# GpSimd's one-hot columns, bias additions and first gather in another order, and the first expert weights split during the last heads

### What is the reference?

```python
xn = layernorm(x)
# attention, 4 heads of 32 after the groups are summed, causal, softmax
y_att = softmax(mask(rope(xn @ Wq + bq) @ rope(xn @ Wk + bk).T / sqrt(32))) @ (xn @ Wv + bv) @ Wo + bo
# experts: softcapped gate, top 2 of 8, weights are the probabilities themselves
probs = softmax(30 * tanh(xn @ w_gate / 30)); top2 = top_k(probs, 2)
y_ffn = sum over e in top2 of (silu(xn @ w1[e]) * (xn @ w3[e])) @ w2[e] * probs[:, e]
x = x + y_att + y_ffn
# second layer: x + attention(layernorm(x)) + mlp(layernorm(x)) with ternary weights
```

### Which lines change?

Four things are reordered in the front. GpSimd adds the biases of 4 residual tiles instead of 8 before it makes columns, makes 12 columns, adds 4 more biases and makes the other 20. After the table is there, it adds 4 biases before the first gather and 4 after it (before: gather, then 8). ScalarE splits the first weight chunk's high part at step 13 (NH - 3) instead of 16, the second's at step 16 instead of 18. VectorE computes the low parts at the ends of steps 14 and 17 instead of 17 and 18. To make room in SBUF, the stacks of q and k, one buffer for three batches each, become three buffers each, and some buffers change places, so that w_hi0 and w_lo0 overlap only stacks whose heads are done. No operation is added or removed.

```diff
-        stack = {w: sb(st, w + "0_stack", [3 * HD, 3, HPG, SEQ], F32R) for w in "qk"}
+        stack = {"q": [None] * 3, "k": [None] * 3}
+        for w, n in (("q", 0), ("q", 1), ("q", 2), ("k", 1), ("k", 2), ("k", 0)):
+            stack[w][n] = sb(st, f"{w}0_stack{n}", [3 * HD, HPG, SEQ], F32R)
...
             eng.wait_ge(wo_in, 32)
-            for n in range(RB):
+            for n in range(RT):
                 bias_residual(n)
             eng.wait_ge(iota_done, IOTAS)
             eng.wait_ge(placed, 1)
-            place(0, TOPK * NT)
+            place(0, 3 * RT)
+            for n in range(RT, RB):
+                bias_residual(n)
+            place(3 * RT, TOPK * NT - 3 * RT)
             eng.wait_ge(placed, 2)
...
             eng.wait_ge(stack_in[BATCH - 1], 96)
+            for n in range(RB, RB + RT):
+                bias_residual(n)
             early["rows"](eng)
-            for n in range(RB, NT):
+            for n in range(RB + RT, NT):
                 bias_residual(n)
...
-                if s == NH:
+                if s == NH - 3:
+                    eng.wait_ge(s_done, 3 * HPG * LATE)
+                    early["split_hi"](eng, 0)
+                elif s == NH:
                     eng.wait_ge(s_done, 3 * NH)
-                    early["split_hi"](eng, 0)
+                    early["split_hi"](eng, 1)
                 elif s == NH + 2:
                     early["first_hi"](eng)
-                    early["split_hi"](eng, 1)
...
-                if s in (NH + 1, NH + 2):
-                    early["split_lo"](eng, s - NH - 1)
+                if s == NH - 2:
+                    early["split_lo"](eng, 0)
+                elif s == NH + 1:
+                    early["split_lo"](eng, 1)
...
         whi, wlo = [], []
+        xth = sb(st, "xs_hi", [P, KC, SLOTS], F32R)
+        xtl = sb(st, "xs_lo", [P, KC, SLOTS], F32R)
+        zero = sb(st, "zero", [P, SLOTS])
         for c in range(CH):
             whi.append(sb(st, f"w_hi{c}", [P, CHW], F32R))
```

More of the change, by code:

```diff
@@ L208, in front_stage @@
         sin_sb = sb(st, "sin_sb", [P, RT, HD])
-        fold = sb(st, "fold", [P, 2 * HD])
         logits = sb(st, "logits", [P, NT, EXPERTS])
@@ L277, in front_stage @@
         bo_rows = sb(st, "bo_rows", [P, D])
+        fold = sb(st, "fold", [P, 2 * HD])
         s_ps = ps(st, "s_ps_l0", [P, 2, SEQ])
@@ L509, in move @@
                     for n, s_ in enumerate(STACK[w]):
-                        eng.dma_start(stack[w][n * HD:(n + 1) * HD, b % 3].bitcast(F32),
+                        eng.dma_start(stack[w][b % 3][n * HD:(n + 1) * HD].bitcast(F32),
                                       moved[w][b][:, s_, :].rearrange("(j d) n -> d j n", d=HD)).then_inc(stack_in[b], 16)
@@ L1038, in scores @@
                 for i in tiles:
-                    eng.matmul(s_of(s, i), stack["q"][:, b % 3, j, i * P:(i + 1) * P], stack["k"][:, b % 3, j, 0:WIDTH[i]],
+                    eng.matmul(s_of(s, i), stack["q"][b % 3][:, j, i * P:(i + 1) * P], stack["k"][b % 3][:, j, 0:WIDTH[i]],
                                start=(i == tiles[0]), stop=False)
@@ L1161, in expert_stage @@
                 xidx = sb(st, "x_idx", [P, 2], I32)
-        xth = sb(st, "xs_hi", [P, KC, SLOTS], F32R)
-        xtl = sb(st, "xs_lo", [P, KC, SLOTS], F32R)
         sg = sb(st, "silu", [P, 2, CSUB * SLOTS])
@@ L1176, in expert_stage @@
         mean = sb(st, "abs_mean", [P, 2])
-        zero = sb(st, "zero", [P, SLOTS])
         abs_in = [sem(f"abs_in{q}") for q in range(2)]
```

### What does the profiler show before the change?

How to read it: one execution, slowest core, us unless ns; L and a number is a source line. 1 busy time by engine, 2 the same in 40 slices (tenths; PEclk the granted TensorE clock), 3 DMA queues, 4 the chain that set the end, 5 groups by cost and what they waited for, 6 DMA issues and landing times.

```text
span 1570.0 us, 25299 instructions
## 1 busy us (share of the span) xinstructions
PE 1442.5 (92%) x9172; PEld 1262.1 (80%) x9172; DVE 990.4 (63%) x1430; ACT 776.6 (49%) x1372; POOL 339.2 (22%) x349
## 2 busy tenths in 40 slices
PE   4878799799999999999999958899999999999997
PEld 4766689799999999999999946777777887877875
DVE  7578756466666666665666545654377667676674
ACT  3366455344444343434444335445476566565673
POOL 7624622176444333100000021220000000000000
PEclk9989899899999999999999979999999999999999
DMA  7754379766666676656566334553445354453531
GB/s 228 214 135 167 130 240 326 250 206 231 235 211 214 228 233 216 224 194 227 200 206 218 124 121 161 187 187 134 122 120 168 103 148 147 121 163 112 141 95 41
DMA packets 169160, 279.91 MB, mean 178 GB/s; under 512 B 10752, under 2 KB 94208, under 8 KB 167040
## 3 DMA queue, kind: packets, MB, share of 16 engines
q1 hardware_dynamic: 154096, 235.45, 46.7%
q0 software_dynamic: 9552, 33.04, 6.2%
q10 hardware_dynamic: 5440, 10.49, 1.8%
HBM read 218.64 MB, written 60.29 MB: 178 GB/s over the span
## 4 chain that ended last, share of the span: by engine, by line
PE 67%; DVE 12%; ACT 8%; DMA 5%; issue 4%; POOL 0%; SPq 0%; ACTq 0%; DVEq 0%; POOLq 0%
PE up L1463 26%; PE y_ps L1484 13%; PE pj_l L2193 11%; PE o_ps_l L2232 3%; PE t_ps_l L2223 3%; DMA x<-r_d 3%; PE mlp_ps L1803 2%; ACT p_l L2015 2%; DVE w_lo L1392 2%; PE hid_ps L1785 2%; PE s_ps_l L2213 2%; DMA w_raw<-in_L_ffn_w 1%; PE pj_l L1003 1%; DVE nmax_l L2096 1%; ACT w_hi L1335 1%
## 5 line engine op out<-in xcount | busy, mean ns | idle before, releaser
L1463 PE MATMUL up<-xs_hi,w_hi 128*128 128x256 f32 x1280 | 362.6, 283 | 10.9 <-DVE xs_lo L1397 6.0
L1463 PE MATMUL up<-xs_lo,w_hi 128*128 128x256 f32 x1280 | 361.5, 282 | 0.0
L1463 PE MATMUL up<-xs_hi,w_lo 128*128 128x256 f32 x1280 | 361.2, 282 | 0.0
L1392 DVE TENSOR_TENSOR w_lo<-w_raw,w_hi 128x3072 fp32r<-128x3072 f32 x80 | 277.1, 3464 | 115.5 <-ACT w_hi L1335 113.7
L1463 PEld LDWEIGHTS up<-xs_hi,w_hi 128*128 128x128 f32 x1280 | 244.5, 191 | 18.4 <-issue 7.4
L1463 PEld LDWEIGHTS up<-xs_lo,w_hi 128*128 128x128 f32 x1280 | 244.6, 191 | 2.4
L1463 PEld LDWEIGHTS up<-xs_hi,w_lo 128*128 128x128 f32 x1280 | 244.6, 191 | 0.0
L1335 ACT CAST w_hi<-w_raw 128x3072 fp32r<-128x3072 f32 x80 | 221.2, 2765 | 27.8 <-DMA w_raw<-in_L_ffn_w 14.5
L2015 ACT ACTIVATE p_l<-s_ps_l,nmax_l 128x512 f32<-128x512 f32 (+3 forms) x256 | 133.7, 529 | 92.3 <-DVE nmax_l L2096 90.3
L2096 DVE TENSOR_REDUCE nmax_l<-s_ps_l 128x1 f32<-128x512 f32 (+3 forms) x256 | 113.5, 485 | 89.4 <-PE s_ps_l L2216 88.4
L1357 ACT ACTIVATE silu<-up 128x512 f32<-128x512 f32 x80 | 48.1, 601 | 210.6 <-PE up L1463 210.6
(11 more groups left out here) (298 smaller groups left out, 2974.8 us busy)
## 6 DMA issues: line engine op xcount, KB each, us to landing
w_raw<-in_L_ffn_w SPq DMA_DIRECT2D x240, 512.0 KB, 4.8
q_stack<-q_moved SPq DMA_DIRECT2D x60, 256.0 KB, 4.4
k_stack<-k_moved SPq DMA_DIRECT2D x60, 256.0 KB, 4.5
q_moved<-q_hi_lo SPq DMA_DIRECT2D x20, 512.0 KB, 2.6
k_moved<-k_hi_lo SPq DMA_DIRECT2D x20, 512.0 KB, 4.5
y_d<-y_rows ACTq DMA_DIRECT2D x20, 512.0 KB, 3.4
xin<-in_L_attn_x SPq DMA_DIRECT2D x4, 1024.0 KB, 6.3
xn_d<-xin SPq DMA_DIRECT2D x4, 1024.0 KB, 4.8
```

The lines of the kernel that those rows point to most:

```text
L1392: eng.tensor_tensor(wlo[s][:], raw[:, r, :], whi[s][:].bitcast(F32), ALU.subtract).then_inc(wlo_done, 1)
L1463: last = eng.matmul(up_ps[q][n][:, j * SLOTS:(j + 1) * SLOTS], w[s][:, at], v[:, k, :], start=(step == 0), stop=(step == 3 * KC - 1))
```

### How fast was the old version?

| what | value |
|---|---|
| median of 3 runs | 1573.34 us (1570.43 to 1576.57) |
| profiled execution: time, span | 1571.97 us, 1570.0 us |
| TensorE busy | 1442.5 us, 92% |
| VectorE busy | 990.4 us, 63% |
| ScalarE busy | 776.6 us, 49% |
| GpSimd busy | 339.2 us, 22% |
| w_hi copy on ScalarE, 128 x 3072 (L1335), mean of 80 | 2765 ns |
| w_lo subtraction on VectorE, 128 x 3072 (L1392), mean of 80 | 3464 ns |

### Did it help?

The kernel needs nearly the same time, 0.50% more.

The changed kernel takes 1581.24 us (median of 6 runs, 1576.28 to 1583.80) against 1571.88 us (6 runs, 1569.11 to 1577.36) for the kernel before. The ratio is 1.0050, 95% interval 1.0032 to 1.0069: slower by about 8 us. The medians themselves lie 9.4 us apart; the ratio with its interval is what this text goes by. The profiled execution has a span of 1577.7 us, against 1570.0 us before.

What follows compares the result with a forecast made beforehand. VectorE paces the heads, then the path runs over table, gather and weight split to up. Table 3.8 us later and additions 5.0 us put up 3.0 us later; plus 3 to 4 us gives 1577 us, range 1568 to 1585.

Steps and rivals of the forecast that it cites:

- The splits lengthen the heads by 5.6 us: Inside the heads: ScalarE's w_hi (2.2 us estimated to push the next head) and VectorE's w_lo (3.35 us) add 5.6 us.
- The table comes 3.8 us later: End of the heads: the slot table ends near 175.5 us, 3.8 us later than before.
- The columns and the products end some 6 us sooner, which brings the table about 1 us: GpSimd in the heads: with 12 columns first, columns and products end 6 us sooner; the table waits about 1 us for them.
- Four bias additions ahead of the gather cost 5.0 us: GpSimd after the table: four additions delay the gather by 5.0 us, to issue near 184 us instead of 175.4.
- The gather's issue, if the second w_lo slows it, up to 3 us more: Hand-over: a possible slowing of the gather's issue by VectorE's second w_lo, up to 3 us more.
- Landing in 5.9 us, transposes in 0.9 us, two copies in 2.3 us: From the gather's issue to up: these three times put the first up matmul at 193.4 us, 3.0 us later.
- VectorE's removed stalls, 3.0 us ahead of an addition and 4.9 us in the first w_lo: VectorE in the hand-over: waits on GpSimd's bias additions before res_l and in w_lo are removed, about 3 + 4.9 us.
- The delay of the first up matmul stays to the end: Behind up: the work keeps its order, so nearly all of the delay stays, plus 3 to 4 us.
- The way to clearly slower, at_chunk held up by the columns for 8 us: VectorE in the heads: at_chunk waits for 12 columns and four additions, about 8 us, 1585 us; over 0.5% slower had 0.22.

### Why was the prediction right on the direction and too small?

The main cause of the loss is that the first weight chunk is split inside the heads, on engines that pace them, and that nothing is given back for it later: the early splits alone, with GpSimd's old order, give a ratio of 1.0045 of the change's 1.0050, and the new order alone 1.0009. Three pairs of kernels differ in the place of the splits (the first pair also in where buffers lie in SBUF, which the other two pairs share). The heads are measured from VectorE's place_f to its slot_token, the hand-over from there to the first up matmul:

| GpSimd's order | splits | heads us | hand-over us | together us | ratio to before |
|---|---|---|---|---|---|
| as before | as before | 37.8 | 18.9 | 56.6 | 1 |
| as before | early | 46.1 | 18.8 | 64.9 | 1.0045 (1.0027 to 1.0064) |
| changed | as before | 37.0 | 21.1 | 58.1 | 1.0009 (0.9993 to 1.0025) |
| changed | early (the change) | 42.6 | 21.2 | 63.8 | 1.0050 (1.0032 to 1.0069) |
| four additions ahead of the table | as before | 37.5 | 12.7 | 50.2 | 0.9956 (0.9940 to 0.9972) |
| four additions ahead of the table | early | 46.2 | 12.8 | 58.9 | 0.9993 (0.9979 to 1.0006) |

The stretches are of one profiled execution each, and two of them with the same work in the heads differed by 1.6 us; from the first up matmul to the end they take 1376.6 to 1382.7 us. The ratios are of all runs. In each pair the early splits make the heads 5.6 to 8.7 us longer and leave the hand-over within 0.1 us of what it was; the time rises by about 0.4% (6 to 7 us).

GpSimd's new order alone has no measurable effect, because a cost and a gain in it cancel. The cost is the late gather: four bias additions now stand ahead of it, and a w_lo slows its issue. Moving the four additions ahead of the wait for the table takes 0.57% off the changed kernel and 0.53% off the one with the splits behind the heads. The gain is that two waits of VectorE for GpSimd are gone: with the gather early and the splits where they were, the hand-over is 12.7 us instead of the 18.9 us of the kernel before.

The point by point reading:

- **The splits lengthen the heads by 5.6 us: right.** The first maximum behind the inserted w_lo starts at 171.31 us, against 164.39 us before. Of these 6.9 us, 1.3 were there already at place_f, ahead of the change; 5.6 us are left.
- **The table comes 3.8 us later: short by 1.0, in the adding up.** The prediction's own two terms, 5.6 us for the splits less about 1 us for the columns, give 4.6 us. Measured are 4.8 us, counted from place_f. The granted clock in the last stretch of the heads is 0.91 where it was 1.00; what that costs was not measured apart.
- **The columns and the products end some 6 us sooner, which brings the table about 1 us: right, but for the first number.** They end 5.0 us sooner, counted from place_f. With GpSimd's new order and the splits left in place, the heads are 37.0 us instead of 37.8.
- **Four bias additions ahead of the gather cost 5.0 us: right.** They take 5.02 us, from 177.94 us on. Moving the same four into GpSimd's idle time ahead of the table lowered the ratio from 1.0050 to 0.9993; that also freed the gather's issue of the w_lo beside it, so the ratio is for both.
- **The gather's issue, if the second w_lo slows it, up to 3 us more: this is the step that failed.** It was named as a possibility and left out of the sum. The two coincide: w_lo runs from 183.90 to 187.26 us, and the first half of the gather takes 4.30 us to issue instead of 1.19. With that w_lo alone moved behind xs_lo it takes 1.19 us again, the hand-over is 18.2 us instead of 21.2, and the ratio 1.0019. With these 3.1 us in it, the sum for the first up matmul would have been plus 6.1 us. The kernel before already showed the like, at the gather for the second tile: beside a w_lo from 215.30 to 218.65 us its second half took 3.64 us.
- **Landing in 5.9 us, transposes in 0.9 us, two copies in 2.3 us: the sum of 9.1 us right by luck (9.3 us measured), the first two terms both off.** Counted as in the prediction, from the end of the gather's issue (189.60 us), the rows land after 4.8 us (194.37 us). The transposes take 1.95 us: TensorE had been idle for 9.94 us, and the granted clock from 194.50 to 198.00 us is 0.50, the lower of its two levels (1.2 GHz). In the kernel before the same transposes took 1.03 us at 1.00.
- **VectorE's removed stalls, 3.0 us ahead of an addition and 4.9 us in the first w_lo: gone, and rightly not in the sum.** They lay on the branch of the weights. The branch of the gather ended last in the changed kernel, and VectorE idled 9.66 us before xs_lo.
- **The delay of the first up matmul stays to the end: right.** From it to the end of the span are 1379.6 us before and 1378.8 after.
- **The way to clearly slower, at_chunk held up by the columns for 8 us: did not come.** at_chunk took 1.68 us before and after. It was the other way round: one of the columns took 1.99 us where the shortest took 0.59.

The forecast was 1577 us, plus 3.7 on the median known then, with 1568 to 1585 as range; the kernel took 1581.24 us. The ratio of 1.0050 (1.0032 to 1.0069) lies on the line between "within 0.5%", which had a chance of 0.65, and "slower by over 0.5%", which had 0.22. The direction and the path over the additions and the gather hold. The size does not: counted from place_f, the first up matmul comes 7.2 us later where 3.0 was forecast, by the 3.1 us of the issue that were put at nothing and the 1.0 us of the table (rounding and the rest: 0.2).

### What carries over to other kernels?

Work that is moved out of a late stage into a stretch where its engine paces everything is paid nearly in full (here 5.6 us for a copy of 2.76 and a subtraction of 3.35 us), so first look at what the late stage really waits for: here it was the gather, and the weights' split fitted beside its landing for 0.7 us at most once the gather was issued early. Put the issue of a gather right behind what it depends on, move the engine's other work into the idle time ahead of it (here worth 0.57% on the changed kernel, and 0.44% below the kernel before with the splits put back), and keep long VectorE subtractions of two SBUF operands away from it.

### What did the runs show of the hardware that was not expected?

- A GpSimd gather's issue waits for a VectorE subtraction that reads two SBUF operands. The first half of the first gather took 4.29 and 4.30 us with a w_lo beside it, and 1.19 us in the five kernels without one; in both slow cases it ended 1.1 us behind that w_lo. The gather for the second tile shows the same in the kernel before (timeline, GpSimd and VectorE):

```profile
215.86 3.64 POOL L1289 DMA_INDIRECT x_rows<-xn_d,x_idx  x1 [0.30 <-issue]
...
215.30 3.35 DVE L1392 TENSOR_TENSOR w_lo<-w_raw,w_hi 128x3072 fp32r<-128x3072 f32 x1
```

  The Trainium skill, page "SBUF — State Buffer", section "Who interferes with whom", says that a VectorE instruction with two SBUF inputs contends with a GpSimd instruction that reads SBUF, and that the port pair they share is an exclusive lock. By that rule, the trace agrees. The same section of the Trainium skill infers that a tensor_tensor does not stall the generation of descriptors. This gather was held by one all the same; it also reads its indices (x_idx) from SBUF, and the runs do not tell which of the two was held.
- The blocked one can wait for more than one instruction. In the kernel before, w_lo waited through four bias additions that stood back to back (8.23 us instead of 3.35), and with the early splits alone through the rest of eight (8.49 us). at_chunk, beside the short columns, did not wait (1.68 us with and without them); one of the columns did. The runs do not tell what decides between the two.
- A pause of TensorE of a few microseconds shows in the granted clock of the stretch that follows. With early additions and early splits TensorE is idle for 5.45 us while VectorE is held by w_lo, and the granted clock right behind the pause is 0.50 (timeline of TensorE, then the window behind the pause):

```profile
175.32 0.58 PE L1050 MATMUL s_ps_l<-k_stack,q_stack 96*128 96x256 f32 x1 [5.45 <-ACT p_l L665]
...
175.30:178.00 2.70, 2.68 (x11) 2.47 (x12) 2.33 (x4) 2.26 (x8) 0.00 (x0) 0.50 0.01 3
```

  The windows of the last stretch of the heads (start:end, length, then busy us and instructions of TensorE's matmuls and loads, VectorE, ScalarE and GpSimd, granted clock, DMA share and GB/s), for the kernel before, for early additions with early splits, and for early additions with splits behind the heads:

```profile
157.80:171.58 13.78, 12.36 (x111) 10.86 (x109) 11.31 (x22) 9.40 (x27) 11.85 (x15) 1.00 0.36 116
```

```profile
158.82:180.99 22.17, 15.14 (x114) 13.17 (x115) 17.42 (x23) 12.69 (x30) 11.75 (x11) 0.85 0.21 72
```

```profile
158.97:172.43 13.46, 13.09 (x115) 11.50 (x116) 11.35 (x23) 9.90 (x28) 11.76 (x11) 1.00 0.32 105
```

Nearly the same matmuls (114 and 115) keep TensorE busy for 15.14 us instead of 13.09 once w_hi and w_lo stand between them. How much of the 8.7 us by which the heads grow is the clock and how much the two instructions (2.8 and 6.0 us) was not measured apart.
